# First attention of a two-layer transformer kernel: order of one iteration and the bank of the turned maxima

### What does this kernel compute?

```python
def _L0_attn_ref(hidden_states, Wq, Wk, Wv, Wo):      # hidden_states: (8, 512, 128)
    q = (hidden_states @ Wq).reshape(b, s, H, D).transpose(0, 2, 1, 3)      # H = 16, D = 64
    k = (hidden_states @ Wk).reshape(b, s, HKV, D).transpose(0, 2, 1, 3)    # HKV = 4
    v = (hidden_states @ Wv).reshape(b, s, HKV, D).transpose(0, 2, 1, 3)
    cos, sin = _rope_tables(s, D)
    q = _apply_rope(q, cos, sin)
    k = _apply_rope(k, cos, sin)
    qg = q.reshape(b, HKV, G, s, D)
    scores = jnp.einsum('bkgqd,bkpd->bkgqp', qg, k) * scale
    scores = jnp.where(causal, scores, jnp.float32(-1e+30))
    probs = jax.nn.softmax(scores, axis=-1)
    out = jnp.einsum('bkgqp,bkpd->bkgqd', probs, v).reshape(b, H, s, D)
    return out.transpose(0, 2, 1, 3).reshape(b, s, H * D) @ Wo

x = x + ga * _L0_attn_ref(h, L0_attn_Wq, L0_attn_Wk, L0_attn_Wv, L0_attn_Wo)
```

### Which lines change?

In an iteration the values of n - 1 and their late step move from the end to the place around the maxima: shift n, exp n, side steps, values n - 1, maxima n + 1, late n - 1, scores n + 2. The turned maxima go to the bank AUX, in turn with the side steps, and no longer to CTX; the two semaphores for them (max0_full, max0_done) are replaced by those of AUX (aux_full, aux_drained), and values no longer wait for a rowmax.

```diff
--- before.py
+++ after.py
@@ -502,7 +502,7 @@
         add = order.add
         st_of, centered, normed_h, tokened = {}, {}, {}, {}
         projected, rotated, value_of, out_of, routed, late_of, late_at = {}, {}, {}, {}, {}, {}, {}
-        cm_at, cm_counts = {}, {"v": 0, "a": 0}
+        cm_at, cm_counts, max_of = {}, {"v": 0, "a": 0}, {}
         units = []
         turned = {"n": 0, "pending": [], "last": [None, None]}
         sel_at, x1_of, value1_of, finished = {}, {}, {}, {}
@@ -612,6 +612,9 @@
                 cm_counts[by] += 1
                 cm_at[u["n"]] = (by, cm_counts[by])
 
+            def maxima(u):
+                max_of[u["n"]] = add("maxima", aux=1, u=u)
+
             def late(u):
                 late_of[u["b"], u["q"], u["i"]] = late_at[u["n"]] = add("late", pool=1, u=u)
 
@@ -619,7 +622,7 @@
                 f()
                 finish_rotations()
             scores(st[0])
-            add("maxima", u=st[0])
+            maxima(st[0])
             scores(st[1])
             for n, u in enumerate(st):
                 older = list(turned["pending"])
@@ -627,22 +630,22 @@
                 add("exp", u=u)
                 for f in side.get(n, []):
                     f()
+                if n:
+                    add("values", u=st[n - 1])
                 if n + 1 < len(st):
-                    add("maxima", u=st[n + 1])
+                    maxima(st[n + 1])
+                if n:
+                    late(st[n - 1])
                 for f in between.get(n, []):
                     f()
                 if n + 2 < len(st):
                     scores(st[n + 2])
                 for f in behind.get(n, []):
                     f()
-                if n:
-                    add("values", u=st[n - 1])
                 newer = [p for p in turned["pending"] if p not in older]
                 turned["pending"] = [p for p in turned["pending"] if p in older]
                 finish_rotations()
                 turned["pending"] = newer
-                if n:
-                    late(st[n - 1])
                 for f in late_side.get(n, []):
                     f()
             add("values", u=st[-1])
@@ -1026,9 +1029,9 @@
         x_full, x_loaded, moments_ready, normed, rot_a, swapped, key_rest = (
             semaphore(n) for n in ("x_full", "x_loaded", "moments_ready", "normed", "rot_a", "swapped", "key_rest"))
 
-        scored, colmax_dve, colmax_act, max0_full, max0_done, shifted, prob_ready, ctx_full, ctx_drained, recip = (
-            semaphore(n) for n in ("scored", "colmax_dve", "colmax_act", "max0_full", "max0_done", "shifted",
-                                   "prob_ready", "ctx_full", "ctx_drained", "recip"))
+        scored, colmax_dve, colmax_act, shifted, prob_ready, ctx_full, ctx_drained, recip = (
+            semaphore(n) for n in ("scored", "colmax_dve", "colmax_act", "shifted", "prob_ready",
+                                   "ctx_full", "ctx_drained", "recip"))
         colmax_ready = {"v": colmax_dve, "a": colmax_act}
         scored1, colmax1_dve, colmax1_act, max_full, max_done, shifted1, prob1_ready = (
             semaphore(n) for n in ("scored1", "colmax1_dve", "colmax1_act", "max_full", "max_done", "shifted1",
@@ -1347,20 +1350,19 @@
                         n = u["n"]
                         by, value = cm_at[n]
                         w.wait_ge(colmax_ready[by], value)
-                        w.wait_ge(ctx_drained, n - 2)
-                        w.wait_ge(max0_done, n)
+                        w.wait_ge(aux_drained, s.aux)
                         for x in range(GRP):
                             a, half = divmod(x, 2)
                             for quad in range(GRP):
                                 par, low = divmod(quad, 2)
                                 at = (2 * par + a) * P + half * HQ + low * QUAD
-                                ins = mm(psum[QUAD * quad:QUAD * (quad + 1), CTX, x * P:(x + 1) * P],
+                                ins = mm(psum[QUAD * quad:QUAD * (quad + 1), AUX, x * P:(x + 1) * P],
                                          colmax[:, n % 2, at:at + QUAD], ident_bf[:, :], start=(x == 0))
-                        ins.then_inc(max0_full, 1)
+                        ins.then_inc(aux_full, 1)
                     elif k == "shift":
                         u = s["u"]
                         i, n = u["i"], u["n"]
-                        w.wait_ge(max0_done, n + 1)
+                        w.wait_ge(aux_drained, drained(max_of[n]))
                         for x in range(GRP):
                             for j in range(0, i + 1, 2):
                                 nj = min(2, i + 1 - j)
@@ -1376,7 +1378,6 @@
                         w.wait_ge(prob_ready, n + 1)
                         w.wait_ge(aux_drained, drained(value_of[b, 1]))
                         w.wait_ge(ctx_drained, n)
-                        w.wait_ge(max0_done, min(n + 3, UNITS))
                         for j in range(i + 1):
                             for c in range(3):
                                 for h in range(GRP):
@@ -1673,7 +1674,8 @@
                     elif k == "scores" and s["u"]["i"] == 0:
                         u = s["u"]
                         n = u["n"]
-                        w.wait_ge(max0_full, n - 1)
+                        if n >= 2:
+                            w.wait_ge(aux_full, max_of[n - 2].aux + 1)
                         w.wait_ge(scored, n + 1)
                         act.copy(colmax[:, n % 2, :].rearrange("p (z c) -> p z c", z=2),
                                  scores_of(u)[:, :, 0, :]).then_inc(colmax_act, 1)
@@ -1970,17 +1972,18 @@
                         u = s["u"]
                         i, n = u["i"], u["n"]
                         if i:
-                            w.wait_ge(max0_full, n - 1)
+                            if n >= 2:
+                                w.wait_ge(aux_full, max_of[n - 2].aux + 1)
                             w.wait_ge(scored, n + 1)
                             dve.tensor_reduce(colmax[:, n % 2, :].rearrange("p (z c) -> p z c", z=2),
                                               scores_of(u).rearrange("p z j c -> p z c j"),
                                               AX.X, ALU.max).then_inc(colmax_dve, 1)
                     elif k == "maxima":
                         n = s["u"]["n"]
-                        w.wait_ge(max0_full, n + 1)
+                        w.wait_ge(aux_full, s.aux + 1)
                         w.wait_ge(shifted, n - 1)
-                        dve.tensor_reduce(rowmax[:, n % 2, :], psum[:, CTX, :].rearrange("p (h k) -> p h k", h=GRP),
-                                          AX.X, ALU.max).then_inc(max0_done, 1)
+                        dve.tensor_reduce(rowmax[:, n % 2, :], psum[:, AUX, :].rearrange("p (h k) -> p h k", h=GRP),
+                                          AX.X, ALU.max).then_inc(aux_drained, 1)
                     elif k == "late":
                         n = s["u"]["n"]
                         w.wait_ge(ctx_drained, n + 1)
```

### What did one profiled run look like?

One profiled execution on the slowest core, in us unless ns is written; L12 is line 12 of the kernel. 1 busy time (PEld: TensorE's weight loads), 2 busy tenths in 40 slices (PEclk: granted clock), 3 DMA queues, 4 the chain that ended last, 5 costly groups with the idle time before them and its releaser, 6 DMA issues.

```text
span 1795.8 us, 81094 instructions
## 1 busy us (share of the span) xinstructions
PE 1601.9 (89%) x37004; PEld 1258.5 (70%) x37004; DVE 1048.0 (58%) x2151; ACT 700.5 (39%) x1135; POOL 848.6 (47%) x802
## 2 busy tenths in 40 slices
PE   6889999999999989888987898998999898978993
PEld 4557676766676767677975677776777777768993
DVE  4657565656578866528426466666656666544334
ACT  2333444344434434344542333333343343334441
POOL 2556565555555657537767063423323242015552
PEclk9999999999999999999998999999999999989997
DMA  9800010101010101043344433324141413026876
GB/s 303 274 20 3 30 39 20 44 26 43 26 38 32 38 28 54 28 146 41 88 75 56 86 63 79 80 49 93 38 95 40 90 47 87 16 77 175 230 224 192
DMA packets 111662, 144.26 MB, mean 80 GB/s; under 512 B 14453, under 2 KB 82681, under 8 KB 110088
## 3 DMA queue, kind: packets, MB, share of 16 engines
q1 hardware_dynamic: 90712, 119.26, 24.1%
q0 software_dynamic: 15808, 16.93, 4.8%
q10 hardware_dynamic: 4800, 2.89, 0.6%
HBM read 91.70 MB, written 54.07 MB: 81 GB/s over the span
## 4 chain that ended last, share of the span: by engine, by line
PE 65%; DVE 19%; issue 5%; ACT 5%; POOL 4%; DMA 2%; POOLq 0%; ACTq 0%; SPq 0%; DVEq 0%
PE psum L1229 61%; DVE colmax L1975 4%; DVE colmax L2084 2%; ACT prob L1685 2%; DVE rowmax L1982 2%; DVE ctx_sum L1987 2%; PE psum L1563 1%; DVE arena L1907 1%; ACT arena L1702 1%; PE psum L1297 1%; DVE rowmax L2092 1%; DMA added_rows<-arena,slot_token 1%; POOL rope_a L2272 1%; POOL rope_b L2274 1%; PE psum L1305 1%
## 5 line engine op out<-in xcount | busy, mean ns | idle before, releaser
L1229 PE MATMUL psum<-arena 128*32 128x32 f32 (+8 forms) x10296 | 573.9, 251 | 26.8 <-issue 16.9
L1229 PEld LDWEIGHTS psum<-arena 128*32 128x32 f32 (+3 forms) x10296 | 451.8, 126 | 105.4 <-issue 60.0
L1702 ACT ACTIVATE arena<-psum 128x1024 f32<-128x1024 f32 (+1 forms) x192 | 169.3, 882 | 305.9 <-PE psum L1229 305.8
L1229 PE MATMUL psum<-prob,ffw 128*32 128x128 f32 x5120 | 206.3, 280 | 11.4 <-DVE rowmax L1982 8.3
L1975 DVE TENSOR_REDUCE colmax<-psum 128x512 bf16<-128x2048 f32 (+2 forms) x96 | 168.5, 1755 | 76.7 <-PE psum L1229 76.7
L2084 DVE TENSOR_REDUCE colmax<-psum 128x256 bf16<-128x768 f32 (+2 forms) x160 | 178.2, 1114 | 56.9 <-PE psum L1229 54.3
L1717 ACT COPY ctx_sum<-psum 128x384 f32<-128x384 f32 x128 | 61.2, 478 | 381.2 <-PE psum L1229 378.5
L2327 POOL TENSOR_TENSOR arena<-ctx_sum 128x256 f32<-128x256 f32 x128 | 93.8, 733 | 226.8 <-DVE ctx_sum L1987 220.9
L1987 DVE RECIPROCAL ctx_sum<-ctx_sum 128x128 f32<-128x128 f32 x128 | 120.9, 945 | 118.6 <-ACT ctx_sum L1717 117.1
L1229 PEld LDWEIGHTS psum<-prob,ffw 128*32 128x32 f32 x5120 | 139.4, 111 | 57.5 <-DVE rowmax L1982 34.0
L2092 DVE TENSOR_REDUCE rowmax<-psum 128x2 bf16<-128x256 f32 (+1 forms) x192 | 97.7, 509 | 138.2 <-PE psum L1229 138.1
(11 more groups left out here) (248 smaller groups left out, 2515.0 us busy)
## 6 DMA issues: line engine op xcount, KB each, us to landing
sent<-in_empty SPq DMA_DIRECT2D x9, 2112.0 KB, 40.4
raw<-rope_b SPq DMA_DIRECT2D x120, 128.0 KB
arena<-in_down_pack SPq DMA_DIRECT2D x39, 320.0 KB, 3.4
arena<-qk_parts SPq DMA_DIRECT2D x96, 128.0 KB
arena<-in_up_pack SPq DMA_DIRECT2D x39, 258.0 KB, 3.2
q_copies<-arena SPq DMA_DIRECT2D x32, 256.0 KB
prob<-q_copies SPq DMA_DIRECT2D x128, 64.0 KB, 3.6
qk_parts<-arena SPq DMA_DIRECT2D x16, 384.0 KB, 3.7
```

The lines of the kernel that those rows point to most:

```text
L1229: return pe.matmul(o, lhsT, rhs, start=start, stop=stop, skip_group_check=True)
L1702: act.activation(probs_of(i)[:, :, h0 * P:(h0 + nh) * P], slot(n)[:, 0:(i + 1) * W].rearrange("p (j c) -> p j c", c=W), ACT.Exp, scale=HD1 ...
```

### How long did it take before?

| | before |
|---|---|
| median of 3 executions | 1800.29 us (1790.06 to 1803.07) |
| profiled execution: its own time, its span | 1797.62 us, 1795.8 us |
| TensorE matmul busy | 1601.9 us, 89% of the span |
| VectorE busy | 1048.0 us, 58% |
| GpSimd busy | 848.6 us, 47% |
| ScalarE busy | 700.5 us, 39% |
| granted TensorE clock, mean | 0.967 of full speed |
| chain that ended last | TensorE 65%, VectorE 19%, ScalarE 5%, issue 5%, GpSimd 4% |

### What was expected?

TensorE was taken to bound the first attention, its idle time being all that could be won: 15.5 (colmax) + 10 (exp) + 4 (rowmax) + 7 (clock) = 37 us. Forecast 1763 us, between 1742 and 1783.

### What happened to the run time?

Slower: a run takes 0.82% more time than it did.

| | before | after |
|---|---|---|
| median of 16 executions each | 1799.08 us (1789.4 to 1809.51) | 1812.36 us (1805.7 to 1822.95) |
| ratio after / before | | 1.0082, 95% interval 1.0059 to 1.0105 |
| profiled execution: its own time, its span | 1797.62 us, 1795.8 us | 1814.49 us, 1812.7 us |
| granted TensorE clock, mean | 0.967 | 0.961 |

The kernel became slower by 0.8%, where 2% faster was forecast. These are the page's lines of the profile after: the span, TensorE's busy tenths and its granted clock in 40 slices, and the chain that ended last by engine.

A forecast was written before the change was run, and what follows sets the result against it.

The forecast's parts named there:

- What bounds the stage: First attention: TensorE sets the pace, busy 87.6 of 92 us a batch; only its idle time can be won.
- 15.5 us from colmax: TensorE's waits for the column maxima: more blocks stand between scores and turning, so all 15.5 us were counted as won.
- 10 from exp: Scores of n + 2 waiting for exp: values n - 1 now also lie in front, so 10 of 11.4 us won.
- 4 from rowmax: Rowmax wait moves from the values to the next shift; shortest units keep a few tenths, so 4 of 8.3 us won.
- the way to the other side: Turned maxima wait for AUX: 0.5 us in 128 iterations, 64 us lost against 37 won, 1827 us; slower over 1%: 0.03.
- The clock, "some 7 us back": If stalls such as colmax's 1.54 us lower the clock in four of eight batches, each regains 92 x 0.02, some 7 us.
- Reaching the end: Nothing behind the first attention changes, so all of the 37 us won there reaches the kernel's end.

### Why was the prediction wrong?

The forecast was 1763 us, a gain of 37; measured were 1812.36 against 1799.08, a loss of 13. **The main cause:** the first attention runs 8 batches of 16 iterations, and two of them, the sixth and seventh, also carry the selection of the experts, steps of some 2 us on VectorE. The new order leaves VectorE no room where these steps stand, and the two batches took 205.4 us instead of 185.0 in the profiled executions. With the selection moved out of these batches (and with it GpSimd's fetches of tokens, of which the sixth batch has none in any case) they took 181.4 us in the new order and 180.9 in the old one, and the whole kernels 1855.66 and 1860.94 us with overlapping ranges. So this loss appears only where both meet. Beside it the change gains little: at the same granted clock a plain batch took 90.0 us in the new order and 90.5 in the old one.

Point by point:

- **What bounds the stage.** That TensorE sets the pace was right, and so was the list of the three waits that the change shortens: for the column maxima (colmax), for exp and for rowmax. They fell from 32.8 us to 12.4. That only TensorE's idle time could be won was not: in a plain batch at full clock its recorded busy time fell from 86.0 to 83.3 us with the same matmuls, while its idle time rose from 4.4 to 6.7. Why the same matmuls fill less time stays open.
- **The step that failed: three of TensorE's waits were added up as a gain, with nothing set against them.** The forecast took 15.5 us from colmax, 10 from exp and 4 from rowmax, 29.5 us or 3.7 for each of the eight batches. Measured at equal clock was a gain of 0.5 us in a plain batch, and a loss of 20.4 us in the two with the selection. Within 40 to 780 us three other waits of TensorE rose by 38.0 us, more than those three fell (20.4): the copy of a projection from 7.3 to 25.6 us, the norm's centring from 0.3 to 15.2, the update of xT from 0 to 4.8. Such sums of waits aren't the time either: in batches 2 to 5 all of TensorE's listed waits rose from 17.1 to 25.7 us, and the batches still became 4.6 us shorter. Of these 4.6 us some 1.7 are one stretch of 3.4 us at half clock less (an estimate, half its length), and the same four batches took 370.0 and 363.1 us in two kernels that run them in the old order.
- **A wait taken away uncovered the next one.** The centring takes VectorE over 2 us, and the 1.54 us of colmax that the forecast counted as won stood behind it. With the values moved, the norm waits for the centring instead (1.92 us); with the norm moved away as well, colmax was back at 20.7 us and the kernel stayed at 1814.96 us.
- **The shared bank.** The forecast named the bank AUX, which ScalarE drains behind exp, as the way to the other side, put nothing for it into its sum, and gave slower by over 1% a chance of 0.03. With the old order and only the bank changed the kernel took 1878.43 us (+83): the turned maxima wait for ScalarE's copy of the projection, which stands behind exp. In the full change the values cover most of it, and some 20 us of waits at the turned maxima stay (15.1 for the copy, 4.8 for xT). The order with the old bank took 1887.13 us (+92), as the turning then waits for the context copy.
- **The selection wasn't looked at.** The rows were read from a batch without it. In the kernel before, a pair of its steps stands ahead of the long values of four blocks; the change moves those values to the other side. It is more the order than the bank: against two plain batches of the same kernel, the two with the selection took 16 us more with the order alone, 6 more with the bank alone, 23 more with both and 0.8 more before. Put one iteration earlier, the steps cost as much in the new order (208.0 us for the two batches) and made the old order as slow there (217.2 us). In-order queues explain it: rowmax stands behind two selection steps in VectorE's queue, and the shift and exp of the next unit wait for rowmax. (The Trainium skill, "PSUM — Partial Sum Buffer", section "Engine vs sequencer instructions", calls the queues of ScalarE, VectorE and GpSimd strictly first in, first out; the traces agree, since VectorE idled for 48.6 us ahead of rowmax in these two batches with selection steps due behind it.)
- **The clock, "some 7 us back": the sign was wrong.** The mean granted clock fell from 0.967 to 0.961 in the profiled executions, and over all executions with a recorded clock its mean is 0.970 before (21 executions) and 0.958 after (18). In batches 6 and 7 stretches of 3.4 us at 1.2 GHz (of 2.4) began behind waits of 1.8 to 3.3 us, six of them, against none before; as an estimate, at half their length, that is 6 x 3.4 / 2 = 10 of the 20.4 us. The forecast tied the clock to the 1.54 us stall, and the stall alone doesn't decide it: a kernel with the same stall in batches 3 to 5 had a clock of 1.00 there.
- **Reaching the end.** The forecast held that all of the change in the first attention reaches the end. The unchanged second attention took 6.9 us more in this pair of profiles. The clock accounts for nearly all of it: it stood at 1.2 GHz for 39.5 us of that stage before and for 52.7 us after, and half of the difference is 6.6 us. Whether the change brings these stretches on stays open. Over ten profiles of ten kernels with that same code, the five with the full change (new order and new bank) took 664.0 to 669.5 us there and the other five 657.5 to 663.5, which speaks for it; but with the selection moved to the end of the first attention the two orders took 664.0 and 663.5.

What also stays open: which single wait in the two batches costs most. Putting the late step (VectorE's reciprocal, GpSimd's product) back to the end of the iteration gave 1818.03 us, no gain; a selection cut into shorter steps wasn't tried.

### What carries over to other kernels?

When an iteration of a software pipeline is reordered, sum what the new order uncovers as well as what it hides: for each move, list what now stands in each engine's queue between a result and its user, and do it for every kind of iteration, the ones with extra side work above all. Work that another engine does "for free" beside a loop is free only at its place: a shift of it by one iteration cost the old order 37 us. A PSUM bank that the loop shares with side steps makes the loop wait for the copies that empty it: here that alone cost 83 us.

### What did the runs show of the hardware?

The same code with the same stall was granted different clocks. In the kernel before, batches 3, 4 and 5 took 92.1 us each, with a stretch of 3.4 us at half clock behind the 1.54 us wait for colmax; with the selection moved to the end, the same batches had the same wait of 1.54 us, a granted clock of 1.00, and took 90.5 us. So one such stretch costs some 1.6 us, close to half its length, and the stall before it doesn't settle whether it comes. Longer waits than 1.54 us passed at full clock too: one of 1.78 us and one of 2.23 us in the seventh batch of the kernel before, while the changed kernel had a stretch at half clock behind one of 1.76 us in its sixth. (The Trainium skill, "TensorE: Matmul & The Clock Gate", section "What's actually happening", says that the throttled state is the default, that activity releases it, and that the monitor isn't aligned to the kernel's start. No run here tests this; the last would fit the same 1.54 us stall with a stretch at half clock behind it in one kernel and none in the other.)
